# Recommender tower on one core: first-round broadcasts of ids, split work on lower table parts and row copies, a new order of layers

### Which function is being tuned?

```python
e = jnp.stack([tbl_0[ids[:, 0]], ..., tbl_25[ids[:, 25]]], axis=1)
combined = jnp.concatenate([dense_features[:, None, :], e], axis=1)        # 27 x 128 per sample
interactions = jnp.einsum('bfd,bgd->bfg', combined, combined)
interactions_flat = interactions[:, _TRIU_I, _TRIU_J]                      # 351 pairs
z = jnp.concatenate([dense_features, interactions_flat], axis=1)
h = jnp.concatenate([z, r_dense_features], axis=1)                         # 607
h = jnp.maximum(h @ W_top1 + b_top1, 0.0)                                  # 512
h = jnp.maximum(h @ W_top2 + b_top2, 0.0)                                  # 256
y = h @ W_top3
```

### What does the change do?

The ids broadcasts of the first round go out between the table loads, each with a semaphore of its own. Those of the second to seventh table go to places of `rows` from the 19th on, four places each; GpSimd waits for the copy to PSUM before it gathers into them. The upper part of a table is made one lookup earlier. Four of the eight lower parts (tables 1, 3, 5 and 7) go from VectorE to GpSimd, behind the gathers 5, 11, 17 and 23. In the first round the row copies of odd banks (1 and 3) go from ScalarE to VectorE, and the layers of the first half stand in another order among the rows and products of tiles 2 and 3. The pace of gathers is shifted by 6 from gather 138 on.

```diff
-PACE = [(0, -2.0), (48, 58.0), (138, 166.0), (282, 354.0)]
+PACE = [(0, -2.0), (48, 58.0), (138, 160.0), (282, 348.0)]
...
-            yield from layer("unblock", 0, 0, *range(NU))
             yield from rows(0, 2, 0)
-            yield from layer("pairs", 0, 0, 0, 1, 2)
-            for n in range(H1 // P):
-                yield from layer("layer1", 0, 0, n)
-                yield from rows(0, 2, n + 1)
+            yield from layer("unblock", 0, 0, 0, 1)
+            yield from rows(0, 2, 1)
+            yield from layer("unblock", 0, 0, 2, 3)
+            yield from rows(0, 2, 2, 3, 4)
             for s in range(TSTEPS):
                 yield "products", 0, 2, s
-                if s < 2:
-                    yield from layer("layer2", 0, 0, s)
+                if s == 0:
+                    yield from layer("pairs", 0, 0, 0, 1, 2)
                 else:
-                    yield from rows(0, 3, s - 2)
+                    yield from layer("layer1", 0, 0, s - 1)
+            yield from rows(0, 3, 0)
+            yield from layer("layer1", 0, 0, 3)
+            yield from rows(0, 3, 1, 2)
+            yield from layer("layer2", 0, 0, 0, 1)
+            yield from rows(0, 3, 3, 4)
             yield from layer("layer3", 0, 0, 0)
-            yield from rows(0, 3, 2, 3, 4)
...
-    FIRST_LOOKUP = 5.8
+    FIRST_LOOKUP = 5.2
...
+    def rows_on_vector(r, g):
+
+        return r == 0 and g % 2 == 1
...
+    LO_BEHIND = {5: 1, 11: 3, 17: 5, 23: 7}
...
+        def ids_place(u):
+
+            if 1 <= u < NL - 1:
+                return rows[:, NG + 4 * (u - 1):NG + 4 * u, :].rearrange("p k d -> p (k d)").bitcast(I32)
+            return ids_spread[:]
...
+        def lo_ready(m):
+
+            return (lo_by_gpsimd if m in LO_BEHIND.values() else lo_by_vector), m // 2 + 1
...
             def spread_ids(u):
-                if u:
+                if u == NL - 1:
+
+                    sp.wait_ge(idb_ready, 1)
+                elif u >= NL:
 
                     sp.wait_ge(idb_ready, u)
...
-                sp.dma_start(ids_spread[:], src).then_inc(ids_spread_landed, 16)
+                sp.dma_start(ids_place(u), src).then_inc(first_ids_landed[u] if u < NL else ids_spread_landed, 16)
...
-            spread_ids(0)
             for m in range(NL):
+                spread_ids(m)
                 load_raw(m)
-                if m == 2:
-                    spread_ids(1)
-                if m == 4:
+                if m == 3:
                     load_dense(0)
-                if m == 6:
-                    spread_ids(2)
             load_dense(1)
-            for m in range(3, NL + 1):
-                spread_ids(m)
...
+            def lower_part(m):
+
+                pool.wait_ge(hi_ready, m + 1)
+                pool.tensor_tensor(table_lo[:, m], raw[m], table_hi[:, m].bitcast(F32), ALU.subtract).then_inc(
+                    lo_by_gpsimd, 1)
...
+                    u, first = divmod(i - NG, 4)
+                    if 0 <= u < NL - 2 and first == 0:
+
+                        pool.wait_ge(idb_ready, u + 2)
...
+                    if i in LO_BEHIND:
+                        lower_part(LO_BEHIND[i])
...
             def products(r, t, s):
...
+                    wait_emptied("rows", r, t, NX - 2)
                     wait_emptied("rows", r, t, NX - 1)
...
             upper_part(0)
+            upper_part(1)
             for stage, r, a, n in stages():
                 if stage == "lookup":
...
-                    if r == 0 and a + 1 < NL:
-                        upper_part(a + 1)
+                    if r == 0 and a + 2 < NL:
+                        upper_part(a + 2)
                     store_lookup(r, a)
-                elif stage == "rows":
+                elif stage == "rows" and not rows_on_vector(r, n):
                     store_rows(r, a, n)
...
+            def store_rows(r, t, g):
+
+                dve.wait_ge(ring_filled, filled("rows", r, t, g))
+                place, _ = emptied("rows", r, t, g)
+                f0, n = XGROUPS[g][0], len(XGROUPS[g])
+                dve.tensor_copy(xt_features(t)[:, f0:f0 + n],
+                                ring[:, place, 0:n * P].rearrange("d (f s) -> d f s", f=n)).then_inc(ring_emptied[place], 1)
...
-            one_hot(0, 0, 0, 1, 2)
+            one_hot(0, 0, 0, 1)
             lower_part(0)
+            one_hot(0, 0, 2)
             for stage, r, a, n in stages():
                 if stage == "lookup":
-                    if r == 0 and a + 1 < NL:
+                    if r == 0 and a + 1 < NL and a + 1 not in LO_BEHIND.values():
                         lower_part(a + 1)
                     one_hot(r, a, 3)
...
+                elif stage == "rows" and rows_on_vector(r, n):
+                    store_rows(r, a, n)
```

More of the change, by code:

```diff
@@ L249, in build @@
         ids_landed = sem("ids_landed")
+        first_ids_landed = [sem(f"first_ids_landed{m}") for m in range(NL)]
         ids_spread_landed = sem("ids_spread_landed")
@@ L260, in build @@
         hi_ready = sem("hi_ready")
-        lo_ready = sem("lo_ready")
+        lo_by_vector = sem("lo_by_vector")
+        lo_by_gpsimd = sem("lo_by_gpsimd")
         w1_ready = sem("w1_ready")
@@ L306, in spread_ids @@
                 src = aps["ids_t"][f:f + 1, r * RS:(r + 1) * RS].to_broadcast([P, RS])
-                sp.dma_start(ids_spread[:], src).then_inc(ids_spread_landed, 16)
+                sp.dma_start(ids_place(u), src).then_inc(first_ids_landed[u] if u < NL else ids_spread_landed, 16)
             def load_raw(m):
                 if m >= NRAW:
-                    sp.wait_ge(lo_ready, m - NRAW + 1)
+                    sp.wait_ge(*lo_ready(m - NRAW))
                 src = aps[f"tbl_{LOOKUP_TABLES[m]}"].rearrange("(p k) d -> p k d", k=KT)
@@ L324, in _ @@
             sp.dma_start(ids_all[:], ids.rearrange("(t p) f -> p t f", p=P)).then_inc(ids_landed, 16)
-            spread_ids(0)
             for m in range(NL):
+                spread_ids(m)
                 load_raw(m)
-                if m == 2:
-                    spread_ids(1)
-                if m == 4:
+                if m == 3:
                     load_dense(0)
-                if m == 6:
-                    spread_ids(2)
             load_dense(1)
-            for m in range(3, NL + 1):
-                spread_ids(m)
             W1, W2 = aps["W_top1"], aps["W_top2"]
-            sp.wait_ge(lo_ready, NL)
+            sp.wait_ge(*lo_ready(NL - 2))
+            sp.wait_ge(*lo_ready(NL - 1))
             sp.dma_start(w1[:, 0], W1[0:D, :]).then_inc(w1_landed, 16)
@@ L350, in _ @@
             sp.dma_start(w2[:], W2.rearrange("(k p) n -> p k n", p=P)).then_inc(weights_landed, 16)
+            spread_ids(NL)
             for r in range(NB):
@@ L413, in lookup @@
                 if r == 0:
-                    pe.wait_ge(lo_ready, m + 1)
+                    pe.wait_ge(*lo_ready(m))
                 for c in range(CH):
@@ L552, in lay_out_ids @@
                 u = r * NL + m
-                act.wait_ge(ids_spread_landed, 16 * (u + 1))
+                if u < NL:
+                    act.wait_ge(first_ids_landed[u], 16)
+                else:
+                    act.wait_ge(ids_spread_landed, 16 * (u - NL + 1))
                 if u >= 2:
@@ L561, in lay_out_ids @@
                     act.wait_ge(gram_dve, step_index(r - 1, T - 1, 2) + 1)
-                act.copy(idb_bank(m), ids_spread[:]).then_inc(idb_ready, 1)
+                act.copy(idb_bank(m), ids_place(u)).then_inc(idb_ready, 1)
             def store_lookup(r, m):
@@ L649, in lower_part @@
                 dve.wait_ge(hi_ready, m + 1)
-                dve.tensor_tensor(table_lo[:, m], raw[m], table_hi[:, m].bitcast(F32), ALU.subtract).then_inc(lo_ready, 1)
+                dve.tensor_tensor(table_lo[:, m], raw[m], table_hi[:, m].bitcast(F32), ALU.subtract).then_inc(
+                    lo_by_vector, 1)
             def one_hot(r, m, *chunks):
```

### What did one profiled run look like?

One profiled execution on the slowest core, in us unless ns is written; L12 is line 12 of the kernel. 1 busy time (PEld: TensorE's weight loads), 2 busy tenths in 40 slices (PEclk: granted clock), 3 DMA queues, 4 the chain that ended last, 5 costly groups with the idle time before them and its releaser, 6 DMA issues.

```text
span 452.5 us, 6535 instructions
## 1 busy us (share of the span) xinstructions
PE 405.6 (90%) x2472; PEld 345.3 (76%) x2472; DVE 272.7 (60%) x401; ACT 233.7 (52%) x452; POOL 276.7 (61%) x295
## 2 busy tenths in 40 slices
PE   3738779969978999999999999999999999999997
PEld 2525468857875678999888678998987689998875
DVE  4658974630639995356768882558578872556320
ACT  2223456344432555768523746669335657676342
POOL 5747577755573677777777767777766676750000
PEclk9768989968989999999999999999999999999999
DMA  8963245111222343222124332222223422210000
GB/s 193 252 145 93 83 142 158 52 42 41 62 54 61 83 119 77 59 59 83 54 65 113 82 92 68 60 59 83 53 70 94 99 71 53 54 48 2 0 2 0
DMA packets 21747, 34.84 MB, mean 77 GB/s; under 512 B 8837, under 2 KB 11405, under 8 KB 21716
## 3 DMA queue, kind: packets, MB, share of 16 engines
q0 software_dynamic: 9216, 18.89, 16.5%
q1 hardware_dynamic: 12484, 15.52, 12.7%
q10 hardware_dynamic: 16, 0.01, 0.0%
HBM read 34.39 MB, written 0.01 MB: 76 GB/s over the span
## 4 chain that ended last, share of the span: by engine, by line
PE 75%; ACT 13%; DMA 5%; issue 4%; DVE 3%; ACTq 0%; SPq 0%; DVEq 0%
PE ring L420 24%; PE gram L457 22%; PE ring L494 9%; PE ring L503 6%; DMA ids_spread<-in_ids_t 5%; PE ring L441 5%; ACT xt L575 4%; PE ring L492 3%; ACT xt L566 2%; DVE onehot L664 2%; PE ring L512 2%; ACT pairs_and_more L586 2%; PE ring L481 1%; ACT A L581 1%; ACT table_hi L549 1%
## 5 line engine op out<-in xcount | busy, mean ns | idle before, releaser
L373 POOL DMA_INDIRECT rows<-in_tbl,ids_all x288 | 275.9, 958 | 127.3 <-issue 77.7
L420 PE MATMUL ring<-onehot,table_hi 125*128 125x512 f32 x256 | 109.9, 429 | 27.5 <-DVE onehot L664 18.2
L457 PE MATMUL gram<-xt 128*128 128x104 f32 x1024 | 126.0, 277 | 5.5 <-ACT xt L575 5.5
L457 PEld LDWEIGHTS gram<-xt 128*128 128x128 f32 x1024 | 121.5, 194 | 9.6 <-ACT xt L575 8.5
L420 PE MATMUL ring<-onehot,table_lo 125*128 125x512 f32 x256 | 103.1, 403 | 0.0
L672 DVE COPY A<-gram 32x208 f32<-32x208 f32 x64 | 32.4, 507 | 109.4 <-PE gram L457 109.3
L420 PEld LDWEIGHTS ring<-onehot,table_hi 125*128 125x128 f32 x256 | 50.0, 195 | 51.6 <-DVE onehot L664 28.2
L664 DVE TENSOR_TENSOR onehot<-idb,vrow 125x1024 fp32r<-125x1024 f32 x64 | 75.3, 1217 | 15.8 <-ACT idb L562 7.0
L664 DVE TENSOR_TENSOR onehot<-gram,vrow 125x1024 fp32r<-125x1024 f32 x64 | 75.1, 1217 | 10.1 <-PE ring L420 8.3
L575 ACT COPY xt<-ring 128x512 f32<-128x512 f32 (+1 forms) x80 | 78.9, 1020 | 1.8 <-PE ring L441 0.9
L566 ACT COPY xt<-ring 128x512 f32<-128x512 f32 x32 | 34.1, 1064 | 83.0 <-PE ring L420 83.0
(11 more groups left out here) (38 smaller groups left out, 207.8 us busy)
## 6 DMA issues: line engine op xcount, KB each, us to landing
ids_spread<-in_ids_t SPq DMA_DIRECT2D x32, 256.0 KB, 3.3
rows<-in_tbl,ids_all POOLq DMA_INDIRECT x288, 2.6
A<-in_tbl SPq DMA_DIRECT2D x3, 448.0 KB
w<-in_tbl SPq DMA_DIRECT2D x3, 448.0 KB
dense<-in_r_dense_features SPq DMA_DIRECT2D x16, 64.0 KB
w<-in_W_top SPq DMA_DIRECT2D x4, 256.0 KB, 2.9
h<-in_tbl SPq DMA_DIRECT2D x2, 448.0 KB
w<-in_W_top SPq DMA_DIRECT2D x1, 512.0 KB
```

Source lines behind the costliest of these rows:

```text
L373: pool.indirect_dma_start(rows[:, i % ROWS, :], None, aps[f"tbl_{f}"], bass.IndirectOffsetOnAxis(ap=ids_all[:, k, f:f + 1].bitcast(U32), a ...
L420: last = pe.matmul(ps, part[:, m, c * KC + k, :], onehot[:, (CH * u + c) % SLOTS, k, :], start=(c == 0 and k == 0 and part is table_hi), s ...
L457: last = pe.matmul(gram[:, s % 2, g // PER_BANK, col:col + QUAD * NA], four, XT[:, s0:s0 + QUAD, 0:NA], start=True, stop=True)
```

### What were the times without the change?

| | before |
|---|---|
| median of 3 runs | 457.44 us |
| profiled execution, own time | 454.31 us |
| its span | 452.5 us |
| granted TensorE clock, mean | 0.962 |
| TensorE busy (matmul) | 405.6 us, 90% |
| VectorE busy | 272.7 us, 60% |
| ScalarE busy | 233.7 us, 52% |
| GpSimd busy | 276.7 us, 61% |
| chain that ended last | PE 75%, ACT 13%, DMA 5%, issue 4%, DVE 3% |

### What was predicted before the run?

The prediction took TensorE to bound the dense parts and VectorE to pace the first round's lookups. Its sum was 457.4 - 14 - 5 + 4 = 442 us, leaned to 441 us, between 432 and 450 us.

### Faster or slower?

The kernel now needs 3.5% less time.

| | before | after |
|---|---|---|
| median of 10 runs | 455.23 us (452.95 to 458.62) | 438.98 us (438.55 to 443.07) |
| ratio to before | | 0.9654, 95% interval 0.9617 to 0.9692 |
| profiled execution, own time | 454.31 us | 442.99 us |
| its span | 452.5 us | 441.2 us |
| granted TensorE clock, mean | 0.962 | 0.969 |

The kernel is 3.5% faster, 16 us. The ten runs after lie in two groups, six near 439 us and four from 440.2 to 443.1 us; the profile is of one of the longer executions, so it shows 11.3 of the 16 us.

What follows compares the result with a forecast made beforehand.

Steps and rivals of the forecast that it cites:

- The lookups end near 56 us, 14 us sooner: First round, VectorE's lookups: ending at 70.0 us before, they should end near 56 us, 14 us sooner.
- first term: First round, VectorE before late lower parts: eight places for the ids broadcasts remove about 11 of 13 us idle.
- Four lower parts less on VectorE give 4.9 us: First-round lookups: VectorE builds four lower parts fewer, of 1.23 us each, which gives 4.9 us.
- GpSimd takes some 4 us back; its last gather for tile 2 ends near 82 us and lands near 85 us, when TensorE wants it near 80 us: First round, tile 2: 54 gathers and four lower parts on GpSimd make TensorE wait, giving back some 4 us.
- The layers' order and the divided row copies give 5 us together: Later first round: layers fill the wait around the unblocking, VectorE's copies shorten ScalarE's rows; an estimated 5 us together.
- The rounds behind are dense, so the gain carries to the end: Rounds after the first: untouched and dense, so the first round's gain should reach the kernel's end.
- GpSimd's lower parts take some 8 us each and hold VectorE up, for about 464 us: Strongest slower case: shared memory delays first-round lookups and gathers, about 464 us; slower by over 1% had chance 0.04.

### Why the forecast total was right and two of its terms were not

The main cause of the 16 us (455.2 to 439.0 us) is that the first round's lookups no longer wait for late ids and late upper parts. VectorE's last one-hot ends at 53.1 us instead of 70.0 us. The broadcasts, in places of their own and issued between the table loads, are the largest part that was run by itself: alone on the kernel before they gave 9.2 us (446.8 us against 456.0 us), and taken out of the changed kernel they cost 7.5 us (446.5 us against 439.0 us). Places and order of issue were never run apart, and all other parts together, without them, gave 9.5 us. The forecast was 441 us, between 432 and 450 us, summed from 457.4 us; measured were 438.98 us, against 455.23 us for ten runs of the kernel before.

- *The lookups end near 56 us, 14 us sooner.* Right in kind, and a little too small: 53.1 us, 16.9 us sooner. Its first term was misplaced, though. It gave about 11 us of VectorE's idling to the eight places (seven in fact: the eighth broadcast waits for the copy of the first). With the places alone the lookups ended 8.2 us sooner, and VectorE still stood idle 8.1 us before lower parts, as ScalarE made the upper part one table late. The rest came with the upper part made one lookup earlier, a part of the change that the forecast had not priced. With the lower parts all on VectorE and the layers in their old order that idling was 1.2 us, the lookups ended 5.6 us sooner than with the broadcasts alone, and the kernel took 440.9 us, 5.9 us less; the earlier upper part is the main difference between these two, and it was not run by itself.
- *Four lower parts less on VectorE give 4.9 us.* This step failed. VectorE did get free sooner, but the way to the end no longer ran through it. With all eight lower parts back on VectorE the kernel took 433.2 us, 5.8 us less than with the split: the lookups ended 3.5 us later at no cost.
- *GpSimd takes some 4 us back; its last gather for tile 2 ends near 82 us and lands near 85 us, when TensorE wants it near 80 us.* The mechanism and the place were right: GpSimd's lower part took 2.40 us (forecast 2 to 3 us), the gather ended at 85.7 us and landed at 87.2 us, TensorE stood ready at 83.4 us. The gather was later than forecast because GpSimd also waited 2.0 us for an upper part, and five gathers beside VectorE's work took 0.4 to 1.0 us longer each, 2.9 us in all. The price was too small: TensorE waited 3.8 us there and 2.1 us for tile 1, and taking the split out gave 5.8 us. The start of tile 2's products was 4.7 us later than with all lower parts on VectorE (89.95 against 85.21 us). In the profiled execution TensorE then ran 13.6 us at a granted clock of 0.52, which the sum had no term for, and by the second round it had lost another 5.4 us against the kernel with all lower parts on VectorE. That second loss is not one of every run: the medians of the two kernels differ by 5.8 us in all, which leaves about 1 us for it. The Trainium skill, "GPSIMD Engine Reference", section "Engine selection", puts an elementwise operation with two inputs on GpSimd at about twice VectorE's time; the trace agrees, with 2.40 us against 1.22 us, a ratio of 1.97.
- *The layers' order and the divided row copies give 5 us together.* This failed as a term of this kernel: with the old order put back it took 439.8 us, not clearly more than with the new one, and the copies gave nothing (432.9 us with all on ScalarE, 433.2 us with the odd banks on VectorE, both with the lower parts on VectorE). Without the late gathers, the new order was worth 7.7 us (440.9 against 433.2 us). The forecast had it as a gain that adds to the others; here it was hidden behind the wait for the gathers of tile 2, which the old order fills with layer work.
- *The rounds behind are dense, so the gain carries to the end.* Right: of the 12.9 us at the end of the first round, the profile has 11.3 us at the end. A gather that came 1.3 us late in the second round accounts for most of the difference; such a wait, of 1.3 to 1.6 us, stands in every kernel with the shifted pace and in neither of the two without it. Whether the pace causes it was not tested.
- *GpSimd's lower parts take some 8 us each and hold VectorE up, for about 464 us.* This way to end slower did not happen: they took 2.4 us, and VectorE's one-hots beside them kept their 1.22 us. The forecast did not show how the 464 us was worked out.

So the near hit was in part luck. Step by step from the kernel before, the medians fall by 9.2 us with the broadcasts (456.0 to 446.8 us), by 5.9 us with the earlier upper part and what came with it (440.9 us), and by 7.7 us with the new order of layers (433.2 us), and rise by 5.8 us with the split (439.0 us). Each step compares medians from different sets of runs, in which the kernel before took from 455.2 to 456.9 us. The forecast had about 11 us for the first step, nothing for the second, 5 us for the third and a small gain for the split. The earlier upper part, which it left out, and an order of layers worth more before the split made up for a split that cost 5.8 us instead of gaining.

### What carries over to other kernels?

Before work is moved to an engine, work out when that engine would finish its own queue if everything else were as fast as planned. GpSimd looked idle 39% of the span before the change, but from 5 to 84 us of the changed kernel it paused only 2.0 us for an upper part, beside the 0.3 us between gathers, and four lower parts of 2.4 us there delayed the products of tile 2. When several changes are made at once, take each out in turn: here the changed kernel without its split was better than the whole (433.2 against 439.0 us), and a part worth 7.7 us showed as 0.8 us while another wait covered it. A buffer that makes each load wait for the last copy cost most at the start, where the queue was full of other loads: the third broadcast of the kernel before took 11.6 us to land, against a median of 3.3 us over all 32. Space that is used only later can be lent to such loads.

### What did the runs show of the hardware?

A gather's instruction takes 0.94 us on GpSimd, but 1.3 to 2.0 us in the changed kernel when it meets a lower part on VectorE, which reads two operands from SBUF. There VectorE's lower part starts at 9.47 us and takes 1.22 us, with the gather of the first row beside it; the second row is GpSimd's own lower part, beside which VectorE's one-hots, with one operand in PSUM, kept their 1.22 us:

```profile
9.54 1.96 POOL L402 DMA_INDIRECT rows<-in_tbl,ids_all  x1 [0.30 <-issue]
...
14.76 2.40 POOL L386 TENSOR_TENSOR table_lo<-A,table_hi 125x1024 fp32r<-125x1024 f32 x1 [2.01 <-ACT table_hi L581]
```

The Trainium skill, "GPSIMD Engine Reference", section "Key points", names VectorE instructions with two SBUF inputs as contending with GpSimd; the trace agrees, with 1.96 us against 0.94 us for the gather.

The gather of the chain at 54.78 us took 5.39 us to land, while the DMA engines were busy 84% of the stretch from 53 to 60 us; the one for tile 2, at a DMA share of 0.21, landed in 2.5 us.

```profile
53.00:60.00 7.00, 4.00 (x28) 3.36 (x27) 2.15 (x5) 3.21 (x5) 5.34 (x6) 1.00 0.84 232
```

So part of the first gather wait is probably traffic, and not GpSimd's queue. It also varies: with the old order of layers, whose stages up to there are the same, TensorE did not wait at this place and waited 1.0 us for a later gather of tile 1.
